# A band attention and feed-forward kernel: input rows transposed by the DMA instead of TensorE, and four bias additions of GpSimd spread over four steps

## The chip, the core and the metric

The kernel runs on one core of a Trainium2 chip. Its engines are TensorE (PE in the profile), VectorE (DVE), ScalarE (ACT), GpSimd (POOL) and SyncE (SP), which issues nearly all transfers. Each engine works through its own list of instructions in order, and semaphores order the engines among each other. The metric is the time of one execution on the device in microseconds (us), as the median of several runs.

## The reference

The input x has 8 batches of 1024 rows with 512 values each.

```
xn  = layernorm(x)
Q, K, V = xn @ Wq + bq, xn @ Wk + bk, xn @ Wv + bv        # 16 heads of 64
scores  = Q @ K^T, 0 where |i - j| > 64                   # a band, zeros stay in the softmax
attn    = softmax(scores) @ V @ Wo + bo
s = xn @ Win + bin_                                       # 64 columns
h = relu(s[..., None] * W1 + b1)                          # 16 inner values per column
ffn = (sum(h * W2) + b2) @ Wout + bout
out = x + attn + ffn
```

## The kernel before

The work is cut into steps. A step takes one pair of heads (128 columns of Q, K and V) of one batch, so a batch has 8 steps, and 64 steps are followed by two that only empty the pipeline. In the code `n` is the number of the step, `b` the batch and `k` the step within the batch. Step n projects pair n, computes scores and weights for pair `j = n - 1`, and weighs values and projects the output for pair `o = n - 2`. Each engine has one function `step`, whose text is the order of its instructions; nothing but that text and the semaphores sets the order.

In every step TensorE does: `scores(0)` and `scores(1)`; `project_qk(0)`; `weigh_values(0)`; `scores(2)` and `scores(3)`; `project_qk(1)`; `project(V_, 0)`; `weigh_values(1)`; two output projections; `project(V_, 1)`; two more; `project_qk(2)`; two more; `project_qk(3)`; and the last two. All large products are made of a high and a low half-precision part (three products for one).

The projections read `xT`, the normalised rows transposed, as a high and a low f16 part. Before the change it is made as follows. ScalarE normalises the eight tiles of 128 rows of batch b + 1 in steps 5, 6 and 7 of batch b (`normalise`, L535) into `xn`. TensorE transposes them block by block (`transpose_x`, L1181), 4 blocks of 128x128 in f32 to a bank of PSUM: banks 0 to 3 (the first four row tiles) in step 7 of batch b, banks 4 to 7 (the other four) in step 0 of the next. For each bank ScalarE writes the high part (`x_high`, L541) and VectorE the low one (`x_low`, L826). `wait_ge(xT_lo, ...)` on TensorE holds output projections until VectorE has emptied a bank that they share.

The weights of a pair (`w_split`) are loaded by SP's queue once their last reader is done (`load_kept`, L235). The attention weights are turned by the DMA: `transpose_weights` (L261) issues a transposing transfer of a 128x1024 tile of f16, 8 per step, and `transpose_values` (L270) two more for V. They are named pT by half of the rows and head: pT01 is the first half of the rows, second head. `weigh_values(0)` of the next step needs the four transfers of pT00 and pT01, `weigh_values(1)` those of pT10 and pT11.

GpSimd normalises the attention weights (`normalise_weights`, L426, waits for `neg_e` of VectorE) and subtracts for the low parts (`weights_low` L441, `output_low` L433). Between, it adds the summed output bias to the residual rows `acc` (`add_biases`, L448): tiles 0, 4, 1 and 5 in step 0 and tiles 2, 6, 3 and 7 at the end of step 1, four additions each time, in each batch. ScalarE writes `p_hi` for the second half only when GpSimd has normalised it, and `qk_high(3)` (the last part of K, which VectorE's `qk_low(3)` completes as `kT_lo`, and which `scores(1)` of the next step needs) stands behind it in ScalarE's list.

## Time and profile before

| what | us |
|---|---|
| median of 3 runs | 1937.52 (1933.26 to 1938.97) |
| the profiled execution, its own time | 1936.3 |
| its span | 1934.6 |
| PE busy | 1838.0 (95%) |
| POOL busy | 1592.3 (82%) |
| DVE busy | 1546.8 (80%) |
| ACT busy | 1511.5 (78%) |
| DMA queue q1, share of 16 engines | 69.4% |

Durations of single instructions are read from the timeline or from the list of groups. A matmul's duration there is longer than the distance to the next one, since they overlap: the distances between starts are what adds up. An idle time is given with its releaser, which is inferred. Matmul records can be missing from a trace.

### The profile page before, as it was taken

Reading aid. Unit: us, or ns where it says so; the run is one execution under the profiler, and the core shown is the slowest. Engines: PE = TensorE matmul, PEld = TensorE weight load, DVE = VectorE, ACT = ScalarE, POOL = GpSimd, SP = SyncE. Lnnn points to the kernel's source line nnn. Section 1 sums busy time; section 2 is a strip of 40 time slices with the busy share of each in tenths; the row PEclk is TensorE's granted clock in tenths of the full one; section 3 lists DMA queues with packets and bytes.
Section 4 is the critical chain, followed back from the end, with each engine's and each line's share of the span. In section 5 each row is a group of like instructions: output and inputs, shape, how many; then the busy total and the mean of one; then the engine's idle time right before and its main releaser. Section 6 shows DMA issues by size and latency. Waiting matters only on the chain.

```text
span 1934.6 us, 41951 instructions
## 1 busy us (share of the span) xinstructions
PE 1838.0 (95%) x13699; PEld 966.5 (50%) x13699; DVE 1546.8 (80%) x4207; ACT 1511.5 (78%) x4089; POOL 1592.3 (82%) x2248
## 2 busy tenths in 40 slices
PE   7889899999999999999999999999999999999996
PEld 4444455455554555455554455555455455554553
DVE  5889878887788877798777887788777897778776
ACT  4989887787787787887787887877787887778774
POOL 3788778987888977988879887898968987889874
PEclk8999999999999999999999999999999999999998
DMA  5578557776688666876659776787657866577666
GB/s 156 132 172 177 123 124 164 174 135 121 120 189 159 138 125 116 190 151 134 136 108 197 153 136 124 135 196 140 135 107 157 192 127 136 115 158 144 137 128 138
DMA packets 745593, 280.56 MB, mean 145 GB/s; under 512 B 682504, under 2 KB 694816, under 8 KB 745376
## 3 DMA queue, kind: packets, MB, share of 16 engines
q1 hardware_dynamic: 745328, 277.87, 69.4%
q8 instruction: 110, 1.80, 0.4%
q14 instruction: 107, 0.88, 0.1%
q10 hardware_dynamic: 48, 0.01, 0.0%
HBM read 84.84 MB, written 25.17 MB: 57 GB/s over the span
## 4 chain that ended last, share of the span: by engine, by line
PE 35%; POOL 35%; ACT 13%; issue 8%; DVE 6%; DMA 2%; SPq 0%; POOLq 0%; DVEq 0%; ACTq 0%
PE ps L1255 19%; POOL probs L426 17%; POOL p_lo L441 13%; PE ps L1270 6%; ACT probs L579 6%; PE ps L1305 3%; PE ps L1241 3%; DVE probs L939 2%; POOL acc L448 2%; POOL oT_lo L433 2%; PE ps L1280 1%; DMA pT_lo<-p_lo 1%; ACT o_sum L654 1%; PE ps L1292 1%; ACT oT_hi L650 1%
## 5 line engine op out<-in xcount | busy, mean ns | idle before, releaser
L1255 PE MATMUL ps<-xT_hi,w_split 128*128 128x512 f16 x3072 | 974.0, 382 | 16.6 <-DVE row_max L939 7.2
L441 POOL TENSOR_TENSOR p_lo<-probs,p_hi 128x256 f16<-128x256 f32 x1008 | 713.4, 708 | 76.5 <-POOL p_lo L441 0.4
L426 POOL TENSOR_SCALAR probs<-probs,inv_l,neg_e 128x256 f32<-128x256 f32 x1016 | 626.5, 632 | 118.3 <-DVE neg_e L958 118.0
L579 ACT ACTIVATE probs<-probs,neg_max 128x256 f32<-128x256 f32 x1024 | 505.8, 498 | 139.6 <-DVE neg_max L946 139.6
L1255 PE MATMUL ps<-xT_lo,w_split 128*128 128x512 f16 x1536 | 585.5, 381 | 0.0
L1255 PEld LDWEIGHTS ps<-xT_hi,w_split 128*128 128x128 f16 x3072 | 301.1, 98 | 400.0 <-issue 32.6
L939 DVE CUSTOM_DVE_ANT_0 probs<-ps,mask,unit_s 128x256 f32<-128x256 f32 x1024 | 432.9, 477 | 43.5 <-PE ps L1241 28.9
L986 DVE SCALAR_TENSOR_TENSOR acc<-ps,unit_o,acc 128x512 f32<-128x512 f32 x512 | 356.5, 738 | 19.0 <-PE ps L1270 18.7
L642 ACT ACTIVATE p_hi<-probs 128x1024 f16<-128x1024 f32 x256 | 267.8, 1053 | 64.0 <-POOL probs L426 63.5
L1270 PE MATMUL ps<-wo_split,oT_hi 128*128 128x512 f16 x1024 | 306.6, 381 | 9.4 <-DVE qT_lo L1028 4.2
L433 POOL TENSOR_TENSOR oT_lo<-o_sum,oT_hi 128x512 f16<-128x512 f32 x128 | 152.5, 1191 | 117.4 <-ACT o_sum L654 116.9
L1255 PEld LDWEIGHTS ps<-xT_lo,w_split 128*128 128x128 f16 x1536 | 150.9, 98 | 161.8 <-issue 1.9
L1305 PE MATMUL ps<-pT_hi,v 128*64 128x256 f16 (+1 forms) x2560 | 195.7, 255 | 28.2 <-DMA pT_lo<-p_lo 25.3
L579 ACT ACTIVATION_READ_ACCUMULATOR probs<-probs,neg_max 128x1 f32 x1024 | 195.5, 191 | 0.0
L1270 PE MATMUL ps<-wo_split,oT_lo 128*128 128x512 f16 x512 | 194.6, 380 | 0.0
L1305 PEld LDWEIGHTS ps<-pT_hi,v 128*64 128x64 f16 x2560 | 138.3, 111 | 83.1 <-issue 70.8
L1241 PE MATMUL ps<-kT_hi,qT_hi 64*128 64x256 f16 x1024 | 141.6, 272 | 28.0 <-DVE kT_lo L1028 18.2
L1028 DVE SCALAR_TENSOR_TENSOR qT_lo<-ps,bias_scaled,qT_hi 128x512 f16<-128x512 f32 x128 | 95.2, 744 | 89.6 <-ACT qT_hi L629 89.5
L1305 PE MATMUL ps<-pT_lo,v 128*64 128x256 f16 (+1 forms) x1280 | 166.5, 253 | 0.0
L1270 PEld LDWEIGHTS ps<-wo_split,oT_hi 128*128 128x128 f16 x1024 | 93.9, 98 | 126.2 <-issue 8.1
L1028 DVE SCALAR_TENSOR_TENSOR kT_lo<-ps,bias_scaled,kT_hi 128x512 f16<-128x512 f32 x128 | 95.1, 743 | 73.1 <-ACT kT_hi L629 72.7
L1241 PE MATMUL ps<-kT_hi,qT_lo 64*128 64x256 f16 x1024 | 140.2, 269 | 0.0
(117 smaller groups left out, 2351.6 us busy)
## 6 DMA issues: line engine op xcount, KB each, us to landing
w_split<-w_kept SPq DMA_DIRECT2D x168, 256.0 KB, 3.1
acc<-in_L_attn_x SPq DMA_DIRECT2D x14, 1024.0 KB, 7.4
out_x<-acc SPq DMA_DIRECT2D x14, 1024.0 KB, 5.8
wo_split<-wo_kept SPq DMA_DIRECT2D x56, 256.0 KB, 2.9
w_kept<-w_split SPq DMA_DIRECT2D x24, 256.0 KB, 3.1
pT_hi<-p_hi SPq DMA_TRANSPOSE x256, 3.2
pT_lo<-p_lo SPq DMA_TRANSPOSE x256, 3.3
acc<-in_L_attn_x SPq DMA_DIRECT2D x4, 512.0 KB, 5.7
```

What stands on the lines that cost most here:

```text
L426: pool.tensor_scalar(probs[:, h, t], probs[:, h, t], inv_l[:, c:c + 1], neg_e[:, c:c + 1], ALU.mult, ALU.add).then_inc(normed, 1)
L433: pool.tensor_tensor(oT[lo][:, cols], o_sum[half][:], oT[hi][:, cols], ALU.subtract) \
L441: pool.tensor_tensor(p_split[lo][:, h, t], probs[:, h, t], p_split[hi][:, h, t], ALU.subtract).then_inc(p_lo, 1)
L579: act.activation(probs[:, h, t], probs[:, h, t], ACT.Exp, bias=neg_max[:, c:c + 1], accum_out=row_sum[:, c:c + 1])
L642: act.activation(p_split[hi][:, h, tiles], probs[:, h, tiles], ACT.Copy).then_inc(p_hi, 1)
L939: dve.tensor_tensor_reduce(out=probs[:, h, t], in0=ps[SCORE_BANK[tp][h]][:, i * WIN:i * WIN + WIN], in1=mask[:], scale=unit_s[:, j % PAIRS ...
L986: dve.scalar_tensor_tensor(acc[:, parity, t], ps[out_bank(pair, t)][:], unit_o[:, pair % PAIRS:pair % PAIRS + 1], acc[:, parity, t], ALU.m ...
L1028: dve.scalar_tensor_tensor(part[lo], ps[QK_BANK[s]][:], bias_scaled[:, Q_ + s % 2, k:k + 1], part[hi], ALU.add, ALU.subtract).then_inc(qk_ ...
L1241: last = pe.matmul(ps[SCORE_BANK[tp][h]][:, i * WIN:i * WIN + WIN], qT[qp][rows, t * P:t * P + P], kT[kp][rows, t * P:t * P + WIN], start= ...
L1255: last = pe.matmul(dst[:], w[wp][:, i, c], xT[xp][:, c, half * LINE:half * LINE + LINE], start=(c == 0 and a == 0), stop=(c == KC - 1 and ...
L1270: last = pe.matmul(ps[out_bank(o, t)][:], oT[op][:, t * P:t * P + P], wo[wp][:], start=(a == 0), stop=(a == 2))
L1305: last = pe.matmul(ps[pv_bank(o, half)][h * D:h * D + D, q0:q0 + (end - first) * P], v[:, o % 2, vp, (4 * half + c) % T, h], pT[half][h][p ...
```

## The change

Batch 0 keeps the transposes on TensorE. For batches 1 to 7 they are gone, and with them the copies out of PSUM. Instead ScalarE writes the high f16 part of two row tiles at a time from `xn` into a new buffer (`rows_high`, an instruction of 128x1024, four per batch: two in step 6, one in step 7, one in step 0), VectorE the low part (`rows_low`, three in step 7, one in step 0), and SP issues 8 transposing transfers per batch into `xT`, four in step 7 and four in step 0. `xT` is laid out by row tile, so that one transfer writes one stretch; a projection therefore reads its 512 columns as four pieces of 128. TensorE waits for the transfers at two places of step 0: `project_qk(0)` and `project(V_, 1)`. In step 0 the output projection of tile 3 now stands ahead of `project(V_, 1)`. The second part of the feed-forward input (`gather(1)`, `network_line(1)`) now stands behind `qk_high(3)` and `qk_low(3)` in step 0.

The four bias additions at the end of step 1 are now one each in steps 2, 3, 4 and 5, behind `output_low(0)`. In the last steps `values_low` and the transfers of V stand earlier.

```diff
-        xT = [sb(f"xT_{part}", [P, KC, N], F16) for part in ("hi", "lo")]
+        xT = [sb(f"xT_{part}", [P, T, KC, P], F16) for part in ("hi", "lo")]
+        x_rows = [sb(f"x_rows_{part}", [P, T, E], F16) for part in ("hi", "lo")]
...
+            def transpose_rows(b, p, part):
+                n = PAIRS * b - 1
+                sp.wait_ge((rows_hi, rows_lo)[part], rows_of(b, p))
+                if p < 2:
+                    sp.wait_ge(v_proj, 2 * n + 1)
+                else:
+                    sp.wait_ge(qk_proj, 4 * n + 4)
+                sp.dma_start_transpose(xT[part][:, two_tiles(p)].rearrange("p t c q -> p (t c) q"),
+                                       x_rows[part][:, two_tiles(p)].rearrange("p t e -> p (t e)")) \
+                    .then_inc(rows_got[p // 2], 16)
...
                 if j == LAST_PAIR:
+                    transpose_values(n - 1)
                     transpose_weights(j, 0, 0, hi)
                     transpose_weights(j, 0, 1, hi)
-                    transpose_values(n - 1)
...
+                def add_bias(t):
+                    pool.wait_ge(out_added, T * (o - 1) + t + 1)
+                    pool.tensor_tensor(acc[:, b % 2, t], acc[:, b % 2, t], bias_row[:], ALU.add).then_inc(bias_added, 1)
...
                 if out_proj:
                     output_low(0)
+                if b > 0 and 2 <= k <= 5:
+                    add_bias((2, 3, 6, 7)[k - 2])
...
-                if k == 1 and proj and b > 0:
-                    add_biases(2)
-                    add_biases(3)
...
+            def rows_high(b, p):
+                act.wait_ge(xn_ready, T * b + 2 * p - 2)
+                if b > 1:
+                    act.wait_ge(rows_got[p // 2], 64 * (b - 1))
+                act.activation(x_rows[hi][:, two_tiles(p)], xn[:, two_tiles(p)], ACT.Copy).then_inc(rows_hi, 1)
...
+            def rows_low(b, p):
+                dve.wait_ge(rows_hi, rows_of(b, p))
+                if b > 1:
+                    dve.wait_ge(rows_got[p // 2], 64 * (b - 1))
+                dve.tensor_tensor(x_rows[lo][:, two_tiles(p)], xn[:, two_tiles(p)], x_rows[hi][:, two_tiles(p)],
+                                  ALU.subtract).then_inc(rows_lo, 1)
...
                     mask_scores(3)
+                if ffn and k == 0 and b > 0:
+                    rows_low(b, 3)
                 if proj:
                     qk_low(0)
...
-                            last = pe.matmul(dst[:], w[wp][:, i, c], xT[xp][:, c, half * LINE:half * LINE + LINE],
+                            last = pe.matmul(by_tiles(dst[:]), w[wp][:, i, c], xT[xp][:, four_tiles(half), c],
...
+                    if k == 0 and b > 0:
+                        pe.wait_ge(rows_got[0], 64 * b)
                     project_qk(0)
...
-                if proj and k == 0:
-                    if attend:
-                        masks_read(2)
-                    transpose_x(b, 4)
-                    transpose_x(b, 5)
...
+                if proj and k == 0 and b > 0:
+                    pe.wait_ge(rows_got[1], 64 * b)
...
-                if proj and ln_next and k == 7:
-                    pe.wait_ge(ffn_added, T * b + T)
-                    transpose_x(b + 1, 0)
-                if proj and ln_next and k == 7:
-                    outputs_added(0)
-                    transpose_x(b + 1, 1)
```

SP's list, from the middle of step 7 into step 0 of the next batch, before (pT is the turned weights of attention, w_split the weights of a projection: V, Q, then K; the brackets name the semaphores waited for):

```order
L261 DMA_TRANSPOSE pT01_hi<-p_hi 128x8x128 [waits p_hi,pv_done]
L235 DMA w_split<-w_kept 128x1024 [waits v_proj]
L235 DMA w_split<-w_kept 128x1024 [waits qk_proj]
L261 DMA_TRANSPOSE pT10_hi<-p_hi 128x8x128 [waits p_hi,pv_done]
L261 DMA_TRANSPOSE pT01_lo<-p_lo 128x8x128 [waits p_lo,pv_done]
L261 DMA_TRANSPOSE pT11_hi<-p_hi 128x8x128 [waits p_hi,pv_done]
L235 DMA w_split<-w_kept 128x1024 [waits qk_proj]
```

The same stretch with the change:

```order
L275 DMA_TRANSPOSE pT01_hi<-p_hi 128x8x128 [waits p_hi,pv_done]
L294 DMA_TRANSPOSE xT_hi<-x_rows_hi 128x8x128 [waits v_proj,rows_hi]
L294 DMA_TRANSPOSE xT_lo<-x_rows_lo 128x8x128 [waits v_proj,rows_lo]
L249 DMA w_split<-w_kept 128x1024 [waits v_proj]
L249 DMA w_split<-w_kept 128x1024 [waits qk_proj]
L294 DMA_TRANSPOSE xT_hi<-x_rows_hi 128x8x128 [waits v_proj,rows_hi]
L294 DMA_TRANSPOSE xT_lo<-x_rows_lo 128x8x128 [waits v_proj,rows_lo]
L275 DMA_TRANSPOSE pT10_hi<-p_hi 128x8x128 [waits p_hi,pv_done]
L275 DMA_TRANSPOSE pT01_lo<-p_lo 128x8x128 [waits p_lo,pv_done]
L275 DMA_TRANSPOSE pT11_hi<-p_hi 128x8x128 [waits p_hi,pv_done]
L249 DMA w_split<-w_kept 128x1024 [waits qk_proj]
```

Two transfers of rows stand ahead of the weights of V, and two more behind those of Q; all that follows in the queue stands behind four more issues. Four more stand at the start of step 0, ahead of the first pT of that step.

GpSimd's list of steps 1 and 2 of a batch, before (p_lo x12 ends step 1):

```order
L441 TENSOR_TENSOR p_lo<-probs,p_hi 128x256 x12
L448 TENSOR_TENSOR acc<-acc,bias_row 128x512 x4
L433 TENSOR_TENSOR oT_lo<-o_sum,oT_hi 128x512
L426 TENSOR_SCALAR probs<-probs,inv_l,neg_e 128x256 x8
L441 TENSOR_TENSOR p_lo<-probs,p_hi 128x256 x4
```

The same place with the change:

```order
L477 TENSOR_TENSOR p_lo<-probs,p_hi 128x256 x12
L469 TENSOR_TENSOR oT_lo<-o_sum,oT_hi 128x512
L489 TENSOR_TENSOR acc<-acc,bias_row 128x512
L462 TENSOR_SCALAR probs<-probs,inv_l,neg_e 128x256 x8
L477 TENSOR_TENSOR p_lo<-probs,p_hi 128x256 x4
```

The four additions between two steps are gone, and one stands between `output_low(0)` and `normalise_weights(0)`, in this and in the three steps after it.

## Rows read from the trace of the kernel before

**Rows 1.** The page: busy time of each engine, share of the span, instructions.

```profile
PE 1838.0 (95%) x13699; PEld 966.5 (50%) x13699; DVE 1546.8 (80%) x4207; ACT 1511.5 (78%) x4089; POOL 1592.3 (82%) x2248
```

**Rows 2.** PE's timeline (start us, us, what): first scores of steps 7, 0 and 1.

```profile
935.43 0.28 PE L1241 MATMUL ps<-kT_hi,qT_hi 64*128 64x256 f16 x2
...
965.12 0.28 PE L1241 MATMUL ps<-kT_hi,qT_hi 64*128 64x256 f16 x2
...
997.75 0.28 PE L1241 MATMUL ps<-kT_hi,qT_hi 64*128 64x256 f16 x2
```

**Rows 3.** PE's timeline in step 0: transposes, what follows them, and a wait.

```profile
974.69 1.04 PE L1181 MATMUL ps<-ident,xn 128*128 128x128 f32 x8
975.56 0.38 PE L1255 MATMUL ps<-xT_hi,w_split 128*128 128x512 f16 x1
...
982.53 0.60 PE L1270 MATMUL ps<-wo_split,oT_hi 128*128 128x512 f16 x2 [0.46 <-DVE xT_lo L826]
```

**Rows 4.** PE's waits from 296 to 1892 us (total, times, longest).

```profile
PE ps L1241 <- DVE kT_lo L1028: 10.2, 10, 1.6
PE ps L1305 <- DMA pT_lo<-p_lo: 8.9, 22, 1.9
```

**Rows 5.** SP's timeline at the end of step 7: weights of V and Q, then pT01_lo.

```profile
956.29 3.19 SPq L235 DMA_DIRECT2D w_split<-w_kept  x2
...
962.26 1.28 SPq L261 DMA_TRANSPOSE pT_lo<-p_lo  x1
```

**Rows 6.** Line 261 from 935 to 1000 us, 17 transposing transfers: issue to landing.

```profile
DMA to landing us min/median/max: 3.0/3.3/4.7
```

**Rows 7.** PE's timeline in step 0: project_qk(0), weigh_values(0), project(V_, 1) begin.

```profile
966.54 0.39 PE L1255 MATMUL ps<-xT_hi,w_split 128*128 128x512 f16 x1
...
969.23 0.25 PE L1305 MATMUL ps<-pT_hi,v 128*64 128x128 f16 x2
...
983.19 0.38 PE L1255 MATMUL ps<-xT_hi,w_split 128*128 128x512 f16 x1
```

**Rows 8.** DVE's timeline in step 0: the last maximum of mask_scores(3).

```profile
976.59 0.19 DVE L946 TENSOR_SCALAR neg_max<-row_max 128x4 f32<-128x4 f32 x1
```

**Rows 9.** Groups of instructions by form (busy us, mean ns of one, idle before).

```profile
L642 ACT ACTIVATE p_hi<-probs 128x1024 f16<-128x1024 f32 x256 | 267.8, 1053 | 64.0 <-POOL probs L426 63.5
...
L448 POOL TENSOR_TENSOR acc<-acc,bias_row 128x512 f32<-128x512 f32 x64 | 79.2, 1268 | 0.0
...
L826 DVE TENSOR_TENSOR xT_lo<-ps,xT_hi 128x512 f16<-128x512 f32 x64 | 42.0, 684 | 21.2 <-ACT xT_hi L541 20.9
...
L971 DVE TENSOR_TENSOR p_lo<-probs,p_hi 128x1024 f16<-128x1024 f32 x4 | 4.7, 1214 | 2.4 <-ACT p_hi L642 2.4
```

**Rows 10.** POOL's timeline: output_low in steps 7 and 0, then step 1 to 2.

```profile
942.50 1.16 POOL L433 TENSOR_TENSOR oT_lo<-o_sum,oT_hi 128x512 f16<-128x512 f32 x1 [4.59 <-ACT o_sum L654]
...
983.52 1.76 POOL L433 TENSOR_TENSOR oT_lo<-o_sum,oT_hi 128x512 f16<-128x512 f32 x1 [1.28 <-ACT o_sum L654]
...
1007.67 5.46 POOL L426 TENSOR_SCALAR probs<-probs,inv_l,neg_e 128x256 f32<-128x256 f32 x8 [1.70 <-DVE neg_e L958]
...
1031.66 4.95 POOL L448 TENSOR_TENSOR acc<-acc,bias_row 128x512 f32<-128x512 f32 x4
...
1037.71 5.75 POOL L426 TENSOR_SCALAR probs<-probs,inv_l,neg_e 128x256 f32<-128x256 f32 x8
```

**Rows 11.** DVE's timeline in step 0: values_low beside the long output_low.

```profile
982.99 1.28 DVE L1033 SCALAR_TENSOR_TENSOR v_lo<-vT,v_neg,v_hi 128x1024 f16<-128x1024 f32 x1
```

**Rows 12.** ACT's timeline at the end of step 2: p_hi of the second half.

```profile
1052.79 1.06 ACT L642 ACTIVATE p_hi<-probs 128x1024 f16<-128x1024 f32 x1 [0.81 <-POOL probs L426]
```

**Rows 13.** PE's timeline: scores(1) of step 3.

```profile
1055.27 0.28 PE L1241 MATMUL ps<-kT_hi,qT_hi 64*128 64x256 f16 x2 [1.32 <-DVE kT_lo L1028]
```

**Rows 14.** The last two steps, DVE's and PE's timeline: values_low, weigh_values(0).

```profile
1906.38 1.39 DVE L1033 SCALAR_TENSOR_TENSOR v_lo<-vT,v_neg,v_hi 128x1024 f16<-128x1024 f32 x1
...
1917.52 0.32 PE L1305 MATMUL ps<-pT_hi,v 128*64 128x128 f16 x2 [8.02 <-DMA pT_lo<-p_lo]
```

More of the change, by code:

```diff
@@ L132, in band_attention_ffn @@
         xT_done, xT_hi, xT_lo = sem("xT_done"), sem("xT_hi"), sem("xT_lo")
+        rows_hi, rows_lo, rows_got = sem("rows_hi"), sem("rows_lo"), [sem(f"rows_got_{half}") for half in range(2)]
         w_hi, w_lo = ([sem(f"w_{part}_{s}") for s in "vqk"] for part in ("hi", "lo"))
@@ L194, in tiles_of, with xT_bank, rows_of, two_tiles @@
             return range(4 * half, 4 * half + 4)
-        def xT_bank(b, i):
-            return FIRST_XT_BANK[i] if b == 0 and i < KC else XT_BANK[i]
+        def xT_bank(i):
+            return FIRST_XT_BANK[i] if i < KC else XT_BANK[i]
+        def rows_of(b, p):
+            return 4 * b - 4 + p + 1
+        def two_tiles(p):
+            return slice(2 * p, 2 * p + 2)
+        def four_tiles(half):
+            return slice(4 * half, 4 * half + 4)
+        def by_tiles(line):
+            return line.rearrange("p (t q) -> p t q", q=P)
         def wait_for_rows(engine, b, half):
@@ L353, in step @@
                     store(b - 1, 0)
+                if proj and k == 7 and not last:
+                    transpose_rows(b + 1, 0, hi)
+                    transpose_rows(b + 1, 0, lo)
                 if proj:
@@ L360, in step @@
                     next_weights(Q_)
+                if proj and k == 7 and not last:
+                    transpose_rows(b + 1, 1, hi)
+                    transpose_rows(b + 1, 1, lo)
                 if attend:
@@ L715, in step @@
                     exps(2)
-                if ffn and k == 0:
-                    x_high(b, 4)
+                if n == 0:
+                    x_high(4)
                 if proj:
@@ L748, in step @@
                     split_high(n + 1, V_)
-                if ln_next and k == 7:
-                    x_high(b + 1, 1)
                 if proj:
@@ L895, in _ @@
             split_low(0, Q_)
-            x_low(0, 0)
+            x_low(0)
             split_low(0, K_)
@@ L899, in _ @@
                 statistics(0, 4 + i)
-                x_low(0, i)
+                x_low(i)
             split_low(0, V_)
@@ L978, in add_output @@
                     if kp == 2 and t == 0:
-                        dve.wait_ge(bias_added, T * bp + T)
+                        dve.wait_ge(bias_added, T * bp + (T if bp == 0 else 4))
+                    if bp > 0 and (kp, t) in ((2, 2), (3, 3), (4, 6), (5, 7)):
+                        dve.wait_ge(bias_added, T * bp + 3 + kp)
                     if pair < PAIRS and t == 0:
@@ L1102, in step @@
                 hidden_unit(0)
+                if ln_next and k == 7:
+                    rows_low(b + 1, 0)
                 row_statistics(0)
@@ L1105, in step @@
                     mean_and_variance(range(T), T * b + 2 * T, b + 3)
-                if ffn and k == 0:
-                    x_low(b, 7)
+                if n == 0:
+                    x_low(7)
                 if 0 < n <= B * PAIRS:
@@ L1127, in step @@
                     step_units(n)
-                if ln_next and k == 7:
-                    x_low(b + 1, 0)
                 if ffn and k == 6:
@@ L1136, in step @@
                 if ln_next and k == 7:
-                    x_low(b + 1, 1)
+                    rows_low(b + 1, 1)
                 hidden_unit(1)
@@ L1153, in step @@
                 if ln_next and k == 7:
-                    x_low(b + 1, 2)
-                    x_low(b + 1, 3)
+                    rows_low(b + 1, 2)
+                if n == LAST_PAIR:
+                    values_low(n)
+                if proj:
+                    qk_low(3)
                 if ffn and k == 0:
                     network_line(1)
-                if proj:
-                    qk_low(3)
                 if split_next:
@@ L1219, in _ @@
                 for i in range(KC):
-                    last = transpose_tile(0, i, t)
+                    last = transpose_tile(i, t)
                     if t == 1:
@@ L1419, in step @@
                     project_out(0)
-                    if proj and k == 0:
-                        pe.wait_ge(xT_lo, T * b + 5)
-                    elif attend:
+                    if attend:
                         masks_read(2)
@@ L1425, in step @@
                 if out_proj and k == 0:
-                    if proj:
-                        pe.wait_ge(xT_lo, T * b + 7)
-                    else:
-                        masks_read(3)
+                    masks_read(3)
                     project_out(2)
+                    project_out(3)
+                if proj and k == 0 and b > 0:
+                    pe.wait_ge(rows_got[1], 64 * b)
                 if proj:
-                    if k == 0:
-                        pe.wait_ge(xT_lo, T * b + T)
+                    if n == 0:
+                        pe.wait_ge(xT_lo, T)
                     elif attend:
```

113 lines of the change are left out of this document (54 added, 59 removed).

## The prediction, made before the changed kernel had run

> **What bounds the kernel now.** I read the page first, then TensorE's timeline step by step, then its waits, and last SP, VectorE and GpSimd around the places where TensorE will wait. TensorE is busy for 95% of the span [rows 1]. A busy share alone proves little, since matmuls overlap, but the timeline shows them one every 0.22 us with no gap through whole steps. Step 7 of a middle batch lasts from 935.43 to 965.12, 29.69 us, and step 0 to 997.75, 32.63 us [rows 2], and the only gap between is 0.46 us [rows 3]. So in steps 7 and 0 what TensorE is spared, the kernel is spared, as long as nothing else is late. In steps 1 to 5 TensorE does have gaps. Its waits from step 1 of batch 1 to the end of batch 7 are led by kT_lo (10.2 us) and by the turned weights pT_lo (8.9 us) [rows 4].
>
> **Transposes off TensorE.** A group of 8 transposes takes 975.56 - 974.69 = 0.87 us of TensorE [rows 3]. There are two such groups in step 7 and two in step 0: 4 x 0.87 = 3.48 us. The wait of 0.46 us for xT_lo goes with them [rows 3]. That is 3.94 us per batch, and 7 x 3.94 = 27.6 us in all, off the path that sets the end.
>
> **What the transfers ask for.** There are three places where TensorE may now wait. I move the times of the batch above by the transposes removed ahead of each.
>
> First, project_qk(0) of step 0 needs four transfers. The queue issued the weights of V and Q by 956.29 + 3.19 = 959.48 [rows 5]; two transfers of rows now stand ahead, at the 1.28 us of a transposing issue [rows 5], so they begin at 956.3 and the weights are out at 960.1. The last two transfers are issued at 960.2 and 961.5. Landing 3.3 us after issue [rows 6], the last is there at 964.8. TensorE comes to project_qk(0) at 966.54 - 1.74 = 964.8 [rows 7]: a tie.
>
> Second, weigh_values(0) needs pT01_lo. It was issued at 962.26 [rows 5]. Now pT10_hi goes at 962.8 and pT01_lo at 964.1, and it lands at 967.4; TensorE wants it at 969.23 - 1.74 = 967.5 [rows 7]. A tie again, if GpSimd has it ready.
>
> Third, project(V_, 1) needs the transfers of tiles 4 to 7. The last waits for rows_low, which stands behind mask_scores(3). That ended at 976.59 + 0.19 [rows 8], now 1.74 earlier, 975.0. rows_low has the shape of the 128x1024 subtraction, 1.21 us [rows 9]; so issue at 976.3 and landing at 979.6. TensorE arrives at 983.19 - 2 x 1.74 - 0.46 + 0.65 = 979.9 (the 0.65 us, three matmuls of 0.22, is the output of tile 3, which now stands ahead). Another tie.
>
> A wait at one of these places delays what comes after, so they overlap in part. The lower end is 0: none of them can be a gain, as TensorE did not wait there before. For the upper end I let one landing take the longest 4.7 us in place of 3.3 at the first and at the third place, 2 x 1.4 = 2.8 us a batch [rows 6].
>
> **The other engines.** ScalarE writes 4 high parts of 1.05 us in place of 8 copies, and VectorE 4 low parts of 1.21 in place of 8 of 0.68 [rows 9]. Both have less work than before, 4.8 us against 5.5 on VectorE. Neither bounds a step here, and I count nothing. If ScalarE's cover in step 6 were gone, the two writes there would cost at most 2.1 us a batch.
>
> GpSimd is where I do count something. x_low read PSUM and one tile of SBUF; rows_low reads two tiles of SBUF. In step 0 output_low took 1.76 us where v_lo of VectorE, with two operands in SBUF too, ran beside it from 982.99, against 1.16 us in step 7 [rows 10, 11]: 0.6 us more from one overlap. Per batch there are four rows_low of 1.21 us, so GpSimd loses between 0 and 4.8 us. In step 7 this comes just ahead of p_lo for pT01_lo, at a tie. It has 4.59 us of idle time at the start of step 7, but that time is ahead of the loss and does not absorb it [rows 10]. I take 1.2 us per batch for all three places and GpSimd together, from 4 overlaps at 0.6 us of which half reaches TensorE: 7 x 1.2 = 8.4 us.
>
> The Trainium skill (SBUF — State Buffer, the section on the two separate sides) says that VectorE and GpSimd share a port pair as an exclusive lock, also where a VectorE instruction has two inputs in SBUF, and that the second one blocks fully until the first ends. The 1.76 us agree with it in direction. By that rule each rows_low would hold GpSimd for its whole length, 4.8 us per batch; the rival below works that out from rows.
>
> **The bias additions.** Before, four additions run from 1031.66 for 4.95 us, and GpSimd starts to normalise in step 2 at 1037.71 [rows 10]. Step 2 began at 1024.49 (step 1 takes 26.74 us), so that is 13.2 us in. In step 1 it began at 1007.67, 9.9 us in, waiting only for neg_e [rows 10]. This lag of 3.3 us reaches TensorE along one chain: ScalarE's p_hi waits 0.81 us for GpSimd [rows 12], kT_hi and kT_lo stand behind it, and scores(1) of step 3 waits 1.32 us [rows 13]. Such a wait is there in each of the 7 batches and is most of the 10.2 us [rows 4]; I take 7 x 1.3 = 9.1 us as gone.
>
> Against it stand the same 28 additions of 1.27 us [rows 9], in front of normalise_weights(0). There GpSimd idles 1.70 us for neg_e [rows 10], which covers an addition if the engine comes to it in time. But it reads SBUF while VectorE computes neg_e, and GpSimd stays close to full in four steps in a row. Bounds are 0 and 1.27 us each. I take 0.15, near the covered end, as the gap is longer than the addition: 28 x 0.15 = 4.2 us. Net -4.9 us. The 8.9 us for pT_lo I leave as they are.
>
> **The tail.** In the last two steps the transfers of V go ahead and v_lo, 1.39 us, leaves VectorE's way. TensorE waits 8.02 us for pT_lo there [rows 14]. v_lo stands ahead of the chain, and so do two issues at 1.28 us. Between 0 and 1.39 + 2 x 1.28 = 4.0 us; I take 2.0.
>
> **Sum.** -27.6 + 8.4 - 4.9 - 2.0 = -26.1 us. The profiled execution took 1936.3 us, so 1910.2. The median of the runs shown is 1937.5, 1.2 us higher, which is less than the runs differ; I say 1910.
>
> **The rivals.**
> - *All ties hold.* Transfers land under cover and GpSimd keeps pace: -27.6 - 9.1 - 2.0 = -38.7, or 1898 us. For it speaks that each place is reached within 0.3 us of the landing even at the median of 3.3 us; against it, that this leaves no slack at all.
> - *The queue is late.* SP works in order and each of the 8 transfers holds it 1.28 us, so pT and the weights behind arrive late: 2.8 us a batch plus the 1.2, and -27.6 + 28.0 - 4.9 - 2.0 = -6.5, or 1930 us at the worst; half of the 2.8 gives 1920. For it speak the landings of up to 4.7 us; against, the median of 3.3.
> - *GpSimd becomes the bound (slower).* rows_low blocks it for 4 x 1.21 = 4.8 us a batch and nothing absorbs it, so that TensorE's 3.94 us come back as waits: +0.9 us a batch, 6 us. With the additions at 0.15 us and the tail this is 1936 + 6 - 4.9 - 2.0 = 1935; with the additions at their upper bound, 28 x 1.27 - 9.1 = +26.5, it is 1967. The middle, 1951, is what I give it. It decides from the point where GpSimd finishes pT01_lo's p_lo more than 4 us later against the scores. For it speaks its fullness; against it, its idle time of 4.59 us in step 7 and that TensorE waits for GpSimd nowhere in steps 7 and 0.
> - *The projections read slower (slower).* Four pieces of 128 columns in place of one run of 512: no row shows such a reading. 4736 matmuls are touched (72 in each of 64 steps, 16 in each batch for the feed-forward part), so 6 ns each would eat the gain, and 10 ns would give 1910 + 47 = 1957. It would show at once in the distance of 0.22 us.
> - *Nothing moves.* The diff and the order show the groups gone from TensorE's list in batches 1 to 7; I give this nothing of its own.
>
> **How the numbers follow.** My forecast 0.62 (1903 to 1915 on its own). All ties hold, 0.12. The queue late, 0.16. GpSimd the bound, 0.06. Slower reading, 0.04. A measurement of this kernel tells about 0.3%, 6 us, from no change. Faster holds the first three and a little of the fourth, 0.91; same takes the low end of GpSimd's case, 0.03; slower its middle and upper part and the last rival, 0.06. The range reaches from all ties holding with a little more in the tail, 1895, to the queue nearly at its worst, 1929.
>
> **What would show it.** In the changed profile steps 7 and 0 should last about 28 and 30.5 us, and no L1181 group after batch 0. TensorE's gaps ahead of project_qk(0), weigh_values(0) and project(V_, 1) of step 0 give the ties; 0 to 0.5 us each would bear me out, over 1.5 us would mean the queue. The wait for kT_lo in step 3 should be gone or under 0.5 us, and GpSimd should start to normalise in step 2 about 10 us in. POOL's groups L426 and L441 longer by more than 5% in steps 7 and 0 would mean the port. The distance of projection matmuls must still be 0.22 us. I am wrong if GpSimd's share rises with new gaps in TensorE in steps 2 to 6.

## The result, and the profile after

The changed kernel takes 1930.4 us (median of 6 runs, 1929.1 to 1934.4), the kernel before 1937.3 us in the runs beside it. The ratio is 0.9962 with a 95% interval of 0.9951 to 0.9974: faster, by 7 us or 0.4%. I had said 1910 us, within 1895 to 1929. The sign is right, the size is not: a quarter of the 26 us came, and the time lies just outside my range.

The page of the changed kernel, for comparison with [rows 1]: busy time by engine, then the shares of the chain that ended last, of which TensorE and GpSimd had 35% each before.

```profile
PE 1817.1 (94%) x13475; PEld 944.4 (49%) x13475; DVE 1533.1 (79%) x4179; ACT 1511.5 (78%) x4061; POOL 1629.1 (84%) x2248
...
POOL 43%; PE 23%; ACT 10%; issue 9%; DVE 6%; DMA 5%; SPq 3%; POOLq 0%; DVEq 0%; ACTq 0%
```

TensorE is busy for 20.9 us less, 224 instructions less, as the change intends. GpSimd has the same 2248 instructions, and they take 36.8 us more. Its normalisation shows it; this is its group in the changed kernel (busy us, mean ns of one, idle before):

```profile
L462 POOL TENSOR_SCALAR probs<-probs,inv_l,neg_e 128x256 f32<-128x256 f32 x1016 | 661.6, 668 | 103.8 <-DVE neg_e L1011 103.8
```

In the kernel before it was 626.5 us at 632 ns.

**Where the time went, step by step.** I took each step's length as the distance between the first scores of two steps in TensorE's timeline, and added up the seven steps of each kind (step 7 of batches 0 to 6, steps 0 to 6 of batches 1 to 7). The differences to before, in us, for the changed kernel and for the experiments that follow. Each column is one profiled execution, and adds up to within 4 us of the difference of the medians:

| | changed | bias_only | rows_only | small_low | early | early_spread | early_small | early_oldbias | old_tail |
|---|---|---|---|---|---|---|---|---|---|
| step 7 | -13.5 | 0.0 | -13.5 | -13.5 | -13.5 | -13.5 | -13.5 | -12.3 | -13.5 |
| step 0 | +4.0 | 0.0 | +11.5 | +1.6 | -7.7 | -8.6 | -10.7 | -9.4 | +6.4 |
| step 1 | +9.5 | -0.3 | +8.9 | +3.3 | +6.5 | -0.4 | +3.0 | +6.4 | +7.5 |
| steps 2 and 3 | -19.2 | -21.0 | -4.0 | -14.5 | -15.5 | -13.6 | -18.1 | -2.5 | -18.8 |
| steps 4 to 6 | +13.9 | +7.4 | +2.6 | +7.0 | +7.6 | +10.6 | +8.7 | +0.6 | +8.8 |
| steps 1 to 6 of batch 0 | -0.2 | +1.2 | -0.4 | -0.7 | +0.6 | -0.2 | -0.4 | +0.7 | -0.8 |
| last two steps | +0.2 | +0.5 | +1.3 | +1.0 | -0.4 | 0.0 | -0.6 | +0.2 | +1.1 |
| ahead of step 1 | -0.9 | -1.8 | -3.8 | -0.6 | -4.3 | -1.6 | -0.7 | -4.2 | -0.8 |

The first scores of step 1 of batch 0 begin between 42 and 46 us in these profiles; nothing in the change touches that stretch, and I leave it out of the reasons.

The first column holds the account: step 7 gives what was counted, steps 2 and 3 give twice what was counted, and steps 0, 1 and 4 to 6 take most of it back. The same in single rows, the first scores of steps 7, 0 and 1 of a middle batch in PE's timeline of the changed kernel (start us, us):

```profile
1162.53 0.28 PE L1298 MATMUL ps<-kT_hi,qT_hi 64*128 64x256 f16 x2
...
1190.29 0.28 PE L1298 MATMUL ps<-kT_hi,qT_hi 64*128 64x256 f16 x2
...
1193.75 0.39 PE L1312 MATMUL ps<-xT_hi,w_split 128*128 128x512 f16 x1 [1.98 <-DMA xT_lo<-x_rows_lo]
...
1222.76 0.28 PE L1298 MATMUL ps<-kT_hi,qT_hi 64*128 64x256 f16 x2
...
1224.65 0.28 PE L1298 MATMUL ps<-kT_hi,qT_hi 64*128 64x256 f16 x2 [1.06 <-DVE kT_lo L1083]
```

Against [rows 2]: step 7 takes 27.76 us instead of 29.69, step 0 takes 32.47 instead of 32.63. Four groups of transposes are gone, and a wait for DMA of 1.98 us stands ahead of project_qk(0), followed by one of 1.06 us in step 1 that was not there. The waits from 296 to 1885 us, batches 2 to 7, put the two in order (total, times, longest); [rows 4] has the kernel before, where no row transfer existed:

```profile
PE ps L1298 <- DVE kT_lo L1083: 13.4, 25, 1.1
PE ps L1312 <- DMA xT_lo<-x_rows_lo: 12.1, 7, 2.5
```

With batch 1 the waits for row transfers add up to 14.0 us: 12.7 ahead of project_qk(0), between 1.0 and 2.5 us in each of the seven batches, and 1.3 ahead of project(V_, 1), in batches 1 and 2 alone.

**Why the row transfer is late.** SP's timeline in the same step 7, changed kernel:

```profile
1181.74 1.23 SPq L275 DMA_TRANSPOSE pT_lo<-p_lo  x1
1183.07 1.29 SPq L275 DMA_TRANSPOSE pT_hi<-p_hi  x1
...
1187.29 1.05 SPq L249 DMA_DIRECT2D w_split<-w_kept  x2
1188.44 1.24 SPq L294 DMA_TRANSPOSE xT_hi<-x_rows_hi  x1
1189.77 1.54 SPq L294 DMA_TRANSPOSE xT_lo<-x_rows_lo  x1
```

From the pT_lo at the top (pT00_lo) the queue never rests. It starts 19.21 us into the step. In the kernel before, the same transfer was issued 18.19 us in; this is SP's timeline of before:

```profile
953.62 1.24 SPq L261 DMA_TRANSPOSE pT_lo<-p_lo  x1
```

So the queue is 1.02 us late before it meets any transfer of rows. It waits there for p_lo, GpSimd's. GpSimd's timeline of the changed kernel in step 7:

```profile
1172.45 6.33 POOL L462 TENSOR_SCALAR probs<-probs,inv_l,neg_e 128x256 f32<-128x256 f32 x8 [1.69 <-DVE neg_e L1011]
1178.75 2.92 POOL L477 TENSOR_TENSOR p_lo<-probs,p_hi 128x256 f16<-128x256 f32 x4
```

and of the kernel before:

```profile
945.35 5.30 POOL L426 TENSOR_SCALAR probs<-probs,inv_l,neg_e 128x256 f32<-128x256 f32 x8 [1.70 <-DVE neg_e L958]
950.62 2.93 POOL L441 TENSOR_TENSOR p_lo<-probs,p_hi 128x256 f16<-128x256 f32 x4
```

Both begin 9.92 us into the step. The eight normalisations take 6.33 us instead of 5.30, and p_lo, at its old length, ends 1.02 us later. What VectorE did meanwhile, in the changed kernel (its timeline):

```profile
1175.41 1.36 DVE L879 TENSOR_TENSOR x_rows_lo<-xn,x_rows_hi 128x1024 f16<-128x1024 f32 x1
1176.70 1.28 DVE L1088 SCALAR_TENSOR_TENSOR v_lo<-vT,v_neg,v_hi 128x1024 f16<-128x1024 f32 x1
```

The second stands beside the normalisation in the kernel before too; the first is the new rows_low. One single normalisation carries all of it; these are the eight in the kernel before and in the changed one (shortest, median and longest in ns):

```profile
L426 POOL TENSOR_SCALAR probs<-probs,inv_l,neg_e x8: 551/556/1546, 945.4 to 950.1; 128x256 f32<-128x256 f32 x8
L462 POOL TENSOR_SCALAR probs<-probs,inv_l,neg_e x8: 554/560/2559, 1172.5 to 1178.2; 128x256 f32<-128x256 f32 x8
```

The longest of the changed kernel starts 0.28 us after rows_low and ends 0.27 us after v_lo.

The last transfer is thus issued 27.24 us into the step, 1.17 later than the 26.07 I had forecast, and TensorE goes on 3.98 us after its issue, where I had counted 3.3 for the landing. 1.17 + 0.68 = 1.85 us, and TensorE comes 0.13 us earlier than forecast: together the wait of 1.98. About half of it is thus the queue's late start, a third the landing. On the mean of the seven batches the last transfer is issued 1.6 us late and the landing adds 0.4. In batches 4 and 6, which have the longest waits, one entry of the queue took longer besides: 2.03 us for an xT_hi in place of 1.28, and 1.56 for the weights of Q in place of 0.43.

**Why kT_lo is late in step 1.** GpSimd's timeline in step 0, changed kernel:

```profile
1202.48 6.36 POOL L462 TENSOR_SCALAR probs<-probs,inv_l,neg_e 128x256 f32<-128x256 f32 x8 [1.70 <-DVE neg_e L1011]
...
1212.82 4.95 POOL L484 TENSOR_TENSOR acc<-acc,bias_row 128x512 f32<-128x512 f32 x4
1217.75 4.33 POOL L462 TENSOR_SCALAR probs<-probs,inv_l,neg_e 128x256 f32<-128x256 f32 x8
```

and of the kernel before, the first of these:

```profile
975.04 4.31 POOL L426 TENSOR_SCALAR probs<-probs,inv_l,neg_e 128x256 f32<-128x256 f32 x8 [1.69 <-DVE neg_e L958]
```

The first normalisation takes 2.05 us longer. Two instructions of VectorE with both operands in SBUF now run beside it (VectorE's timeline, changed kernel), the new rows_low and v_lo, which before came later, beside output_low [rows 11]. They have met from both sides: counted from the start of the step the normalisation begins 2.27 us later, behind TensorE's wait, and v_lo 1.56 us earlier.

```profile
1204.14 1.22 DVE L879 TENSOR_TENSOR x_rows_lo<-xn,x_rows_hi 128x1024 f16<-128x1024 f32 x1
...
1206.60 1.28 DVE L1088 SCALAR_TENSOR_TENSOR v_lo<-vT,v_neg,v_hi 128x1024 f16<-128x1024 f32 x1
```

The lengths make a ladder: 4.31 us with none of these beside it, 5.30 with one, 6.33 and 6.36 with two. Behind the normalisation stand the four additions of step 0 that the change left where they were. ScalarE, in the changed kernel, then waits for the second normalisation, and kT_hi stands behind that in its list:

```profile
1220.02 1.06 ACT L689 ACTIVATE p_hi<-probs 128x1024 f16<-128x1024 f32 x1 [3.38 <-POOL probs L462]
...
1223.14 0.67 ACT L676 ACTIVATE kT_hi<-ps,bias_scaled 128x512 f16<-128x512 f32 x1
...
1223.84 0.75 DVE L1083 SCALAR_TENSOR_TENSOR kT_lo<-ps,bias_scaled,kT_hi 128x512 f16<-128x512 f32 x1 [5.10 <-ACT kT_hi L676]
```

The last row is VectorE's. It sat idle for 5.10 us ahead of kT_lo, so its own extra work is not what makes kT_lo late.

This is the chain that the change shortens in steps 2 and 3 [rows 12, 13], and it now comes up in steps 0 and 1.

**What the longer waits cost on top.** In the batch whose gap was 2.54 us, step 0 took 34.50 us. TensorE's timeline there:

```profile
961.42 0.48 PE L1312 MATMUL ps<-xT_hi,w_split 128*128 128x512 f16 x1 [2.54 <-DMA xT_lo<-x_rows_lo]
961.69 0.63 PE L1312 MATMUL ps<-xT_lo,w_split 128*128 128x512 f16 x1
962.12 1.06 PE L1312 MATMUL ps<-xT_hi,w_split 128*128 128x512 f16 x2
```

and the table by windows (window, us, busy time of PE, PEld, DVE, ACT and POOL, the granted clock as a share, DMA share, GB/s):

```profile
957.40:960.90 3.50, 1.48 (x25) 1.08 (x24) 2.09 (x10) 2.00 (x3) 3.04 (x6) 1.00 1.09 240
960.90:964.40 3.50, 2.98 (x8) 1.17 (x9) 3.46 (x12) 2.17 (x9) 3.12 (x5) 0.60 0.96 180
964.40:971.00 6.60, 6.60 (x71) 3.88 (x70) 2.26 (x12) 3.65 (x12) 1.86 (x3) 0.95 1.07 234
```

After the gap the matmuls follow each other at 0.43 us instead of 0.22: the granted clock is at its lower level, 1.2 GHz instead of 2.4, for some microseconds. The next batch but one has a gap of 2.43 us, keeps its clock and takes 32.79 us, so the fall cost 34.50 - 32.79 - 0.11 = 1.6 us in that one step. With the rows' part alone (rows_only) four batches out of seven did this: three with gaps of 2.72, 2.52 and 2.66 us and steps of 34.3 to 34.4, and batch 1 with 3.81 us and a step of 38.58. In the changed kernel one step 5 does it too, with a gap of 2.14 us for row_max, and takes 31.46 us where before it took 27.23; that one step is 4.2 of the 5.6 us that step 5 lost in all. In the kernel before, the longest gap between 110 and 1890 us is 1.89 us, and the clock does not fall there.

### The profile page after: what moved, and what is told of

It reads as the page before. It is cut to its first block, busy times and chain, and to the rows that moved or that the text cites. A ratio compares the mean times of both kernels' runs of the same rounds, so it can differ in the third digit from the quotient of the medians.

```text
span 1928.6 us, 41593 instructions
## 1 busy us (share of the span) xinstructions
PE 1817.1 (94%) x13475; PEld 944.4 (49%) x13475; DVE 1533.1 (79%) x4179; ACT 1511.5 (78%) x4061; POOL 1629.1 (84%) x2248
## 4 chain that ended last, share of the span: by engine, by line
POOL 43%; PE 23%; ACT 10%; issue 9%; DVE 6%; DMA 5%; SPq 3%; POOLq 0%; DVEq 0%; ACTq 0%
POOL probs L462 22%; POOL p_lo L477 14%; PE ps L1312 13%; ACT probs L623 4%; PE ps L1327 4%; PE ps L1362 4%; POOL oT_lo L469 3%; DMA pT_lo<-p_lo 3%; DVE probs L992 2%; PE ps L1298 2%; SPq L275 2%; ACT o_sum L701 1%; POOL acc L489 1%; POOL acc L484 1%; ACT oT_hi L697 1%
## 5 line engine op out<-in xcount | busy, mean ns | idle before, releaser
L477 POOL TENSOR_TENSOR p_lo<-probs,p_hi 128x256 f16<-128x256 f32 x1008 | 721.3, 716 | 77.1 <-POOL p_lo L477 0.9
L462 POOL TENSOR_SCALAR probs<-probs,inv_l,neg_e 128x256 f32<-128x256 f32 x1016 | 661.6, 668 | 103.8 <-DVE neg_e L1011 103.8
L1041 DVE SCALAR_TENSOR_TENSOR acc<-ps,unit_o,acc 128x512 f32<-128x512 f32 x512 | 356.3, 738 | 19.2 <-PE ps L1327 19.2
L469 POOL TENSOR_TENSOR oT_lo<-o_sum,oT_hi 128x512 f16<-128x512 f32 x128 | 148.5, 1160 | 88.3 <-ACT o_sum L701 88.2
L1298 PE MATMUL ps<-kT_hi,qT_hi 64*128 64x256 f16 x1024 | 142.0, 272 | 36.8 <-DVE kT_lo L1083 21.3
```

The source lines that it names most:

```text
L462: pool.tensor_scalar(probs[:, h, t], probs[:, h, t], inv_l[:, c:c + 1], neg_e[:, c:c + 1], ALU.mult, ALU.add).then_inc(normed, 1)
L469: pool.tensor_tensor(oT[lo][:, cols], o_sum[half][:], oT[hi][:, cols], ALU.subtract) \
L477: pool.tensor_tensor(p_split[lo][:, h, t], probs[:, h, t], p_split[hi][:, h, t], ALU.subtract).then_inc(p_lo, 1)
L1041: dve.scalar_tensor_tensor(acc[:, parity, t], ps[out_bank(pair, t)][:], unit_o[:, pair % PAIRS:pair % PAIRS + 1], acc[:, parity, t], ALU.m ...
L1298: last = pe.matmul(ps[SCORE_BANK[tp][h]][:, i * WIN:i * WIN + WIN], qT[qp][rows, t * P:t * P + P], kT[kp][rows, t * P:t * P + WIN], start= ...
```

## The experiments

First the two parts of the change alone, then its suspected costs taken away one by one. Runs 1 to 4 were made on one chip, 5 to 8 on another, each set with its own runs of the kernel before (medians 1936.4 and 1935.5 us); across sets I compare the ratios.

**1. The bias additions alone.** The kernel before, with

```diff
+                if b > 0 and 2 <= k <= 5:
+                    add_bias((2, 3, 6, 7)[k - 2])
...
-                if k == 1 and proj and b > 0:
-                    add_biases(2)
-                    add_biases(3)
```

> The kernel before, with the four bias additions of steps 2 to 5 alone; rows are transposed on TensorE as before. Theory A (the additions give a little, the rows nothing): steps 2 and 3 shorter by 1.3 us a batch each, steps 4, 5 and 6 longer by 0.6 each, so 0.8 us a batch and 1931 to 1933 against 1937. Theory B (the additions make GpSimd so full that they spoil the rest): no faster than before, 1937 or more.

Measured: 1925.7 us, ratio 0.9946 (0.9933 to 0.9958), 10.7 us faster than before, and by the ratios 0.16% faster than the full change, though the two intervals overlap a little. The gain is twice what I had counted, and larger than either theory had it. Its waits show why (bias_only, same stretch):

```profile
PE ps L1310 <- DMA pT_lo<-p_lo: 7.7, 22, 0.9
PE ps L1246 <- DVE kT_lo L1033: 6.3, 18, 0.7
```

The wait for kT_lo falls from 10.2 us in 10 waits [rows 4] to 6.3 us in 18: the seven long ones of step 3 shrink from 9.3 us to 1.8, and small ones come up in steps 4 and 5. I had stopped there. But GpSimd's late start in step 2 was felt in step 2 as well, where TensorE waited 11.0 us in all (for qT_lo, pT_lo, oT_lo and, behind the pT transfers in the queue, the weights, above all) and now waits 1.5; in step 3 it is 15.2 and 5.3. Together 19.4 us of waits, of which I had named 9.1. Steps 4 to 6 lose 7.4 us.

**2. The rows' transposition alone.** The changed kernel with the old block of additions.

> The changed kernel with the bias additions back at the end of step 1. Theory A: TensorE waits some 2 us for the row transfers ahead of project_qk(0) in step 0 and about 1 us for kT_lo in step 1, which takes back the 3.9 us of the transposes, so 1933 to 1938. Theory B (the additions spoil it): the waits are gone with them, and the gain of the rows shows, 1910 to 1918.

Measured: 1937.7 us, ratio 1.0007 (0.9999 to 1.0016). The larger part of the change, on which I had put 21 us, yields nothing.

```profile
PE ps L1293 <- DVE kT_lo L1078: 14.7, 16, 1.6
PE ps L1307 <- DMA xT_lo<-x_rows_lo: 13.0, 7, 2.7
```

13.5 us come in step 7 and 20.4 us go in steps 0 and 1. Of its step 0, 3.4 us more than in the changed kernel lie in batch 1 alone: there the last row transfer took 5.2 us to land in this profile and 3.4 in that of the changed kernel, and the clock fell behind it. So what the full change gains is the bias additions' part, less some of it.

**3. Low parts of the rows cut to 8 columns.** From batch 2 on, rows_low writes 8 of its 1024 columns per partition, so the low part of the rows is mostly that of an earlier batch. The same transfers go at the same places in the queue.

```diff
+                if b > 1:
+                    dve.tensor_scalar(x_rows[lo][:, 2 * p, 0:8], xn[:, 2 * p, 0:8], 1.0, None, ALU.mult).then_inc(rows_lo, 1)
+                    return
```

> The changed kernel with rows_low cut down to 8 columns of one tile from batch 2 on, so the low parts of the rows are not computed; the transfers all remain. Theory A in its GpSimd form (rows_low holds GpSimd, which delays the turned weights, the queue and kT_lo): the first normalise_weights of step 7 falls from 6.3 us to about 5.3, the wait for the row transfers from 2.0 us to 1 or less, the time by 1.5 to 2.5 us in each of 6 batches, 1916 to 1922. Theory C (the queue and the transfers are what is late, whatever GpSimd does): GpSimd faster, but TensorE's wait of 2.0 us stays within 0.3 us and the time within 4 us of 1930.

Measured: 1918.8 us, ratio 0.9912 (0.9898 to 0.9926), 0.5% or about 10 us less than the changed kernel, for 24 VectorE instructions of 1.3 us cut short.

```profile
PE ps L1315 <- DMA xT_lo<-x_rows_lo: 6.6, 6, 1.9
...
PE ps L1301 <- DVE kT_lo L1086: 4.3, 13, 0.7
```

The wait for the rows halves, and kT_lo goes from 13.4 to 4.3 us, while the wait for weights rises from 3.1 to 10.8. From batch 2 on pT00_lo is issued 18.17 to 18.39 us into step 7, as in the kernel before (18.19). So about half of the wait for rows, and two thirds of that for kT_lo, come from rows_low.

The cut takes the instruction from VectorE too, so the gain might be VectorE's own time. The changed kernel's trace speaks against it at both places. kT_lo finds VectorE idle, as shown above. And SP's waits for rows_low itself are these, from 296 to 1885 us (total, times, longest), of which one, 0.23 us, lies in step 7; the others stand in step 0, ahead of the last transfers of tiles 4 to 7:

```profile
SPq L294 <- DVE x_rows_lo L879: 5.3, 5, 2.4
```

At these two places what is left is that it holds GpSimd.

**4. The rows earlier.** rows_low and the transfers of rows move ahead in their lists: VectorE writes the low part of tiles 0 and 1 in step 6 and those of the next two pairs of tiles at the places in step 7 that come free, and SP issues the first pair ahead of pT00_hi and the second pair ahead of the weights of V.

```diff
                 if proj and k == 7 and not last:
+                    transpose_rows(b + 1, 0, hi)
+                    transpose_rows(b + 1, 0, lo)
...
+                    transpose_rows(b + 1, 1, hi)
+                    transpose_rows(b + 1, 1, lo)
...
-                if ln_next and k == 7:
-                    rows_low(b + 1, 2)
+                if ln_next and k == 6:
+                    rows_low(b + 1, 0)
```

> The changed kernel with the row work earlier: rows_low of tiles 0 and 1 in step 6 where VectorE waits for K, of tiles 2 and 3 after qk_low(1) in step 7; the two transfers of tiles 0 and 1 ahead of pT00_hi in step 7, those of tiles 2 and 3 right behind pT01_hi, so all four stand ahead of the weights of V and Q. Theory C, and A: the last of the four is issued some 2.5 us earlier against the step and the wait of 2.0 us falls to 0.5 or less; 1914 to 1922. Theory B: the same 1930. If GpSimd is the bound, the wait only moves, to pT_lo or kT_lo, and the time stays above 1925.

Measured: 1911.0 us, ratio 0.9879 (0.9864 to 0.9894). This beats both kernels, and my forecast by 3 us: 1.2% or 23 us below the kernel before, and 0.8% or 16 us below the changed one, with the same work. SP's timeline in step 7, which starts at 1150.57 here:

```profile
1162.97 1.24 SPq L294 DMA_TRANSPOSE xT_hi<-x_rows_hi  x1
1164.31 1.40 SPq L294 DMA_TRANSPOSE xT_lo<-x_rows_lo  x1
...
1172.70 1.32 SPq L294 DMA_TRANSPOSE xT_hi<-x_rows_hi  x1
1174.11 1.28 SPq L294 DMA_TRANSPOSE xT_lo<-x_rows_lo  x1
1175.44 1.05 SPq L249 DMA_DIRECT2D w_split<-w_kept  x2
```

The last row transfer goes out 23.54 us into the step instead of 27.24. The wait for the rows is 0.2 us in all from batch 2 on, and step 0 of this batch lasts 30.22 us: the 32.63 of before less two groups of transposes (the 1.93 us that step 7 gained) and the 0.46 us. This batch is the best; the seven steps 0 average 31.6. The term of 27.6 us for the transposes was real, and in the changed kernel the waits of 14.0 us for row transfers took back half of it. What is left beside pT_lo is the weights, now behind (8.6 us in 7 waits), and kT_lo:

```profile
PE ps L1298 <- DVE kT_lo L1083: 9.9, 22, 1.0
PE ps L1312 <- DMA w_split<-w_kept: 8.6, 7, 2.2
```

The longest of these waits, 2.18 us in step 0 of batch 3, is again followed by the lower clock, and that step takes 34.12 us. GpSimd is held here as in the changed kernel: its longest normalisation in step 7 takes 2.55 us in this batch. So the gain is the queue's.

**5. The block of additions in step 0 spread as well.** On top of early, the four additions of step 0 go one by one into the gap ahead of the normalisation and to the end of steps 0 and 1.

```diff
+                if proj and b > 0 and k < 2:
+                    add_first((0, 4)[k])
...
-                if k == 0 and proj:
+                if n == 0:
                     add_biases(0)
                     add_biases(1)
...
+                if proj and b > 0 and k == 1:
+                    add_first(1)
+                if proj and b > 0 and k == 0:
+                    add_first(5)
```

> The kernel with the rows' transfers and low parts made earlier (early, 1911 us), and on top of it the four bias additions of step 0 (tiles 0, 1, 4, 5) no longer in one block of 4.95 us, but one each in the gap of steps 0 and 1 and at their ends. Theory A, GpSimd's block in step 0 makes kT_lo late in step 1 (gap 0.90 us a batch there in early, 0.22 before): step 1 falls by about 0.7 us, 7 x 0.7 = 4.9 us, in all 1906 us; each addition elsewhere costs up to 0.15 us. Theory B, GpSimd's total work counts, not its place: 1911 us, no change. Theory C, the additions in the gap delay normalise there more than the block did: 1914 to 1918 us.

Measured: 1911.2 us, ratio 0.9876 (0.9863 to 0.9889): no change against early (0.9879), as theory B had it. But step 1 does what theory A says, it falls by 1.0 us in each batch (6.9 us in the table) and its wait for kT_lo is gone. Steps 4 to 6 and steps 2 and 3 lose 4.9 us again, kT_lo in step 3 above all, which goes from 1.8 to 6.4 us of waits. The addition of tile 1 now stands at the end of step 1, ahead of GpSimd's work for step 2. So it is shown that the block takes part in the wait of step 1, and that spreading it over these places gives the gain back in steps 2 to 6; that the addition at the end of step 1 does that is my reading, and was not tried by itself. The remaining difference of the two profiles lies ahead of step 1 of batch 0 and I have no reason for it.

**6. Early, with the low parts cut.** As in 3, on top of early.

> As early, but from batch 2 on rows_low writes only 8 of its 1024 columns per partition (so the low part of the rows is mostly that of an earlier batch): VectorE's 24 instructions of about 1.2 us with two inputs in SBUF shrink to a few tenths. If they hold GpSimd (normalise 6.3 against 5.3 us beside one), steps 0, 1 and 7 lose their remaining gaps of about 1 us each: 6 x 1 to 2 = 6 to 12 us, 1899 to 1905 us. If what remains in early has nothing to do with them: 1911 us within 2.

Measured: 1904.2 us, ratio 0.9840 (0.9821 to 0.9858), 0.4% or 7.5 us below early. In the table step 1 becomes 3.5 us shorter than in early, step 0 3.0. GpSimd's timeline in step 7:

```profile
1159.27 5.35 POOL L462 TENSOR_SCALAR probs<-probs,inv_l,neg_e 128x256 f32<-128x256 f32 x8 [1.69 <-DVE neg_e L1014]
```

Without a full rows_low beside it the normalisation takes 5.35 us, as in the kernel before (5.30), and not 6.33: the step of the ladder goes with the instruction. This bounds what rows_low costs once no row transfer is late, about 1.2 us in each of the 6 batches; its results lack the low parts of the rows, so it is no version to use.

**7. The old tail.** The changed kernel with the last two steps as before: V's transfers behind the turned weights, v_lo ahead.

```diff
-                    transpose_values(n - 1)
...
+                    transpose_values(n - 1)
...
+                    values_low(n - 1)
```

> The changed kernel (1930 us) with the last two steps in the old order: the transfers of V behind those of the turned weights, and v_lo again ahead in VectorE's list. The prediction counted 2.0 us for the new order: 1932 us. Rival: v_lo and the two issues stood beside other waits there, the wait for pT_lo is set elsewhere (by GpSimd's p_lo): 1930 us, and the last two steps as long as in the changed kernel, 38.7 us.

Measured: 1928.3 us, ratio 0.9969 (0.9958 to 0.9980), against 0.9962 (0.9951 to 0.9974) for the changed kernel: no difference that can be measured. In the profiles the last two steps, from their first scores to the start of the last matmul, take 39.7 us in the old order and 38.7 in the new, and took 38.5 in the kernel before. The waits for pT_lo merely change places; the longest in the changed kernel (PE's timeline):

```profile
1895.82 0.25 PE L1362 MATMUL ps<-pT_hi,v 128*64 128x128 f16 x2 [4.00 <-DMA pT_lo<-p_lo]
1909.87 0.32 PE L1362 MATMUL ps<-pT_hi,v 128*64 128x128 f16 x2 [5.62 <-DMA pT_lo<-p_lo]
1915.99 0.32 PE L1362 MATMUL ps<-pT_hi,v 128*64 128x128 f16 x2 [3.35 <-DMA pT_lo<-p_lo]
```

and with the old tail:

```profile
1906.43 0.32 PE L1361 MATMUL ps<-pT_hi,v 128*64 128x128 f16 x2 [8.11 <-DMA pT_lo<-p_lo]
1911.64 0.32 PE L1361 MATMUL ps<-pT_hi,v 128*64 128x128 f16 x2 [2.44 <-DMA pT_lo<-p_lo]
```

All waits of this stretch together are 14.4 us in the changed kernel and 14.6 with the old tail.

**8. Early, with the old block of additions.**

> As early, but with the old block of bias additions (tiles 2 and 3 at the end of step 1). Moving them was worth 10.7 us alone and 7.3 us on top of the rows' change. If the two parts of the change do not disturb each other once the rows come early: 1911 + 10.7 = 1922 us. If they still share GpSimd's room in steps 2 to 5: 1916 to 1918 us.

Measured: 1919.0 us, ratio 0.9917 (0.9904 to 0.9930). By the ratios the bias additions are worth 0.54% by themselves, 0.45% on top of the rows as the change has them, and 0.38% on top of the early rows (10.5, 8.7 and 7.4 us). The two parts may disturb each other by 2 to 3 us, which is less than the uncertainty of such a difference between four ratios (each is known to about 0.13%, or 2.5 us); so whether they do is open. The lateness is what mattered: by themselves the rows are worth nothing as the change has them, and 0.8% or 16 us when early.

## Why the prediction was wrong

**The transposes off TensorE** (-27.6 us): right as a saving of TensorE's time. Step 7 lost 1.93 us per batch against 1.74 counted, and step 0 gets down to 30.22 us in the early version against my 30.5. The distance of the projections' matmuls stayed at 0.22 us, so they do not read slower.

**The first tie, and the term of 8.4 us, is the step that failed.** I had the last row transfer land at the very moment TensorE comes, and took 1.2 us per batch for the three ties and GpSimd together, from GpSimd's loss alone. In the table steps 7, 0 and 1 together gain nothing (-13.5 + 4.0 + 9.5): all of the 27.6 us came back where I had counted 8.4. The first tie alone cost 1.8 us per batch on the mean, because two things move together: the transfer waits in SP's queue behind pT00_lo, pT00_lo waits for GpSimd, and GpSimd is held by rows_low, an instruction that the change itself adds. I had worked out the tie with GpSimd undisturbed, and the loss of GpSimd apart from it. In my own working the queue goes from pT00_lo, issued at 953.62, to the last row transfer without rest, so all that GpSimd loses ahead of it arrives at the tie; I did not follow it there, and looked for the loss at pT01_lo. The landings, for which I had taken the median, added 0.4 us. The third tie held in five batches; in batches 1 and 2 project(V_, 1) waited 0.92 and 0.37 us. weigh_values(0) waited 0.15 us in the batch shown.

**GpSimd beside rows_low.** One overlap held it 1.03 us, against the 0.6 us I had read from [rows 10, 11]. There I misread the rows: v_lo ran from 982.99 to 984.27 and output_low began at 983.52, so they overlapped for 0.75 us only, and 0.6 us of hold came from that. Of rows_low's 1.36 us, all beside the normalisation, the same share makes 1.1. The prediction named this sign (L426 longer by over 5% would mean the port): it is 19% there. In early_small the hold goes when the instruction does. The rule of the Trainium skill (SBUF — State Buffer, the section on the two separate sides), that the second engine blocks fully until the first ends, agrees with the trace: one normalisation of 0.56 us takes 2.56 and ends 0.27 us after v_lo. A hold comes out shorter than the instruction of VectorE, since the normalisation already under way at its start runs on, here for 0.28 of the 1.36 us. I had seen the effect and given it too small a price.

I also priced it only where it meets a tie, and had no loss in step 1 at all. Step 1 lost 9.5 us, of which 6.2 are gone in small_low, and in early it still loses 6.5 though hardly any row transfer is late (0.6 us of waits in all). It takes both, the longer normalisation and the block of additions behind it: the wait of TensorE for kT_lo in step 1, 4.5 us in the changed kernel, is gone in early_spread without the block, and in early_small without rows_low. Some 3 us of step 1 stay in small_low and early_small, mostly as waits for pT_lo and for acc, and no run takes them apart.

**The bias additions** (-4.9): the mechanism was right, the size was not. Alone they gave -10.7. The chain that I followed ended in one wait of 1.3 us in step 3 (0.34 to 0.47 us in the changed kernel), and the same late start cost another 1.4 us per batch in step 2, as waits with four other names. On the other side, with the additions alone steps 4 to 6 lost 7.4 us, where I had counted 4.2 for all 28 of them. The two errors partly cancel.

**The tail** (-2.0): not to be measured. The waits move from one transfer to the next with their sum kept; the 0.9 us by which the profiles differ is within what the runs leave open.

**By the rivals.** "The queue is late" is the case that came, at its worst value of 1930, which I had given 0.16 in all and cut my range 1 us short of. That the time met its worst value is in part luck, since its mechanism was only half mine: I had the landings and the issue times in it, and the larger part was where the queue starts. That GpSimd would become the bound had 0.06, and the changed page shows it nearer to that: its share of the chain that ended last rose from 35% to 43%.

## What to carry to other kernels

When a transfer lands at the moment it is wanted, find out what else moves the queue ahead of it before calling it a tie: here one VectorE instruction of 1.3 us slowed GpSimd by 1.0, that delayed an unrelated transfer, and with the clock and the landings the whole gain of the step was gone. A transposition moved from the busiest engine to the DMA paid here only once its issue had slack: moved forward by 3.7 us, where the landings spread over 2.3 (3.1 to 5.4 us). That order of issues was worth 16 us, twice the change itself. When an engine starts late, add up all waits of the step by every name and not only the one at the end of the chain that you found first.

## What the runs showed of the hardware that I had not expected

- A gap of TensorE of 2.54 us cost 1.6 us more than itself, since the granted clock was at 1.2 GHz for the microseconds behind it. Gaps of 2.14 us in the same kernel and 2.18 us in early were followed by the lower clock too, one of 2.43 us in the changed kernel was not: the length of the gap alone does not tell.
- Eight GpSimd normalisations of 128x256 took 4.31 us alone, 5.30 us beside one VectorE instruction of about 1.3 us with two operands in SBUF, and 6.33 to 6.36 us beside two. GpSimd's record shows no idle time for it: one instruction of 0.56 us is recorded as 1.55 or 2.56.
- The transposing transfers of rows took 3.1 to 5.4 us from issue to landing with a median of 3.4, much as those of the turned weights [rows 6], and held SP for 1.28 us each on the median; single issues took up to 2.03 us ahead of the first tie.
